# An edge lookup with a 4-block table and PSUM one-hots, and memory rows as the moving operand

**Profiler page.** One profiled execution on the slowest core, in us unless ns is written; L12 is line 12 of the kernel. 1 busy time (PEld: TensorE's weight loads), 2 busy tenths in 40 slices (PEclk: granted clock), 3 DMA queues, 4 the chain that ended last, 5 costly groups with the idle time before them and its releaser, 6 DMA issues. The chain is left out here.

```text
span 27799.5 us, 373742 instructions
## 1 busy us (share of the span) xinstructions
PE 22252.2 (80%) x110888; PEld 18756.6 (67%) x110888; DVE 18389.6 (66%) x38886; ACT 10973.8 (39%) x18916; POOL 16581.7 (60%) x12518
## 2 busy tenths in 40 slices
PE   8968888888888886444698885888876988957998
PEld 6757777777777774112487773778754887837888
DVE  5546666666666663896777774877756787744443
ACT  2336666666666652354223332233332233330000
POOL 2238888888888861000477770777743777716776
PEclk9979999999999987555555556555555555565555
DMA  0012212222222210000132220222211332303333
GB/s 23 11 33 37 37 37 37 37 37 37 37 37 37 37 27 21 6 1 8 56 90 86 86 84 20 87 87 86 86 54 47 90 88 85 88 22 93 103 103 96
DMA packets 673580, 1509.56 MB, mean 54 GB/s; under 512 B 224402, under 2 KB 301207, under 8 KB 671388
## 3 DMA queue, kind: packets, MB, share of 16 engines
q0 software_dynamic: 524288, 1116.47, 16.6%
q1 hardware_dynamic: 148252, 380.32, 4.1%
HBM read 1482.72 MB, written 6.95 MB: 54 GB/s over the span
## 5 line engine op out<-in xcount | busy, mean ns | idle before, releaser
L2219 POOL DMA_INDIRECT fm_ring<-in_table,fm_rowsT x8192 | 8769.2, 1070 | 3573.4 <-issue 2390.6
L1569 POOL DMA_INDIRECT f_from_src<-source_table,f_src_row x4096 | 7148.7, 1745 | 1331.0 <-issue 1313.0
L1819 PE MATMUL bank<-f_spread,f_is_low 128*128 128x320 f32 x32768 | 5501.8, 331 | 1174.9 <-DVE f_spread L1701 1174.0
L2414 DVE SCALAR_TENSOR_TENSOR fm_acc<-fm_spread,fm_wt,fm_acc 128x1024 f32<-128x1024 f32 x4064 | 5002.6, 1282 | 1881.7 <-ACT fm_spread L2570 1733.6
L1819 PEld LDWEIGHTS bank<-f_spread,f_is_low 128*128 128x128 f32 x32768 | 5316.5, 206 | 1237.8 <-issue 1237.8
L2733 PEld LDWEIGHTS bank<-fm_mix,fm_ring 128*128 128x128 f32 x16384 | 4449.0, 321 | 1064.4 <-DMA fm_ring<-in_table,fm_rowsT 452.7
L2733 PE MATMUL bank<-fm_mix,fm_ring 128*128 128x8 f32 x16384 | 4386.1, 341 | 381.3 <-DMA fm_ring<-in_table,fm_rowsT 337.0
L2735 PE MATMUL bank<-fm_mix,fm_ring 128*128 128x8 f32 x16384 | 4574.0, 353 | 0.0
L2735 PEld LDWEIGHTS bank<-fm_mix,fm_ring 128*128 128x128 f32 x16384 | 4322.2, 322 | 0.0
L1755 ACT ACTIVATE f_is_low<-f_apart,f_one 128x512 fp32r<-128x512 f16 x4096 | 2963.6, 724 | 2222.6 <-PE bank L1819 1782.2
L2570 ACT ACTIVATE fm_spread<-bank 128x512 f32<-128x512 f32 x4096 | 2218.5, 594 | 3092.4 <-PE bank L2779 2222.8
(11 more groups left out here) (388 smaller groups left out, 26190.5 us busy)
## 6 DMA issues: line engine op xcount, KB each, us to landing
f_low_row<-dst_bits SPq DMA_DIRECT2D x256, 512.0 KB
f_high_row<-dst_bits SPq DMA_DIRECT2D x256, 512.0 KB
fm_ring<-in_table,fm_rowsT POOLq DMA_INDIRECT x8192
g_adj<-in_adj SPq DMA_DIRECT2D x64, 1024.0 KB, 5.2
f_from_src<-source_table,f_src_row POOLq DMA_INDIRECT x4096
fm_stacked<-fm_parts SPq DMA_DIRECT2D x96, 64.0 KB, 2.0
f_w<-in_experts_w SPq DMA_DIRECT2D x4, 1152.0 KB
out<-x_resident SPq DMA_DIRECT2D x1, 4096.0 KB, 16.2
```

The costliest lines, as they stand in the source:

```text
L1569: pool.indirect_dma_start(out=from_src[k][:, c, :], out_offset=None, in_=scratch[0][:, :], in_offset=bass.IndirectOffsetOnAxis(ap=src_row[ ...
L1819: last = pe.matmul(region(b), is_low[r][:, b * P:(b + 1) * P], spread[c // TOGETHER % 2][:, q, c % TOGETHER, :, :].rearrange("p h f -> p ( ...
L2219: pool.indirect_dma_start(out=ring[k % RING][:, j, :], out_offset=None, in_=io["table"][:, :], in_offset=bass.IndirectOffsetOnAxis(ap=rows ...
L2414: dve.scalar_tensor_tensor(out=acc[w % 2][:, cc, :], in0=spread[n % AHEAD][:, :], scalar=wt[:, c, d:d + 1], in1=acc[w % 2][:, cc, :], op0= ...
```

**Timings so far.**

| what | value |
|---|---|
| median of 3 runs | 27763.92 us |
| the profiled execution, its own time | 27801.31 us |
| its span in the trace | 27799.5 us |
| granted TensorE clock, mean of the span | 0.686 |
| busy: TensorE matmul, weight load | 22252.2, 18756.6 us |
| busy: VectorE, ScalarE, GpSimd | 18389.6, 10973.8, 16581.7 us |
| edge loop: gathers on GpSimd | 4096, 1745 ns each |
| memory loop: gathers on GpSimd | 8192, 1070 ns each |

**Task.**

```python
# layer 2, edges (the self loops, one per token, are added behind the edge sums)
h = (x_flat @ W_gat).reshape(M, HEADS, NUM_EXPERTS)
a_src, a_dst = (h * att_src).sum(-1), (h * att_dst).sum(-1)
e = leaky_relu(a_src[src] + a_dst[dst], 0.2)
ee = exp(e - e_max[dst])
denom = segment_sum(ee, dst, M)
agg = segment_sum(h[src] * (ee / denom[dst])[:, :, None], dst, M)
...
# layer 8, memory: 8 heads, 16 rows of keys_table and values_table per token and head
scores, indices = product_key_top16(x @ Wq_pk, pk_keys)
w = softmax(scores)                                   # (tokens, 8, 16)
k = (keys_table[indices] * w[..., None]).sum(-2)      # (tokens, 8, 128)
v = (values_table[indices] * w[..., None]).sum(-2)
x = x + causal_attention(x @ Wq, k, v) @ Wo
```

**Patch.** In the edge loop the target is split at 9 bits instead of 10: 4 blocks of near one-hots, 64 far places. The table holds two float32r parts in place of three bfloat16 splits (128 rows out in place of 96), and one-hots, masked rows and the folding operand are float32r. Each half batch takes 4 comparisons on VectorE and 4 matmuls per group, before 8 and 8. The far one-hots that the spread multiplications read lie in PSUM, in the bank that held the second buffer of looked-up target values; one such buffer is left, and a select waits for the scores of the batch before it.

In the memory loop the mixing weights become the stationary operand (32 columns: 8 heads at one of 4 places, zeros elsewhere) and the gathered row the moving one (256 columns). Four rounds accumulate into one bank, which ScalarE then copies, TensorE transposes and ScalarE lays into the keys and values. The mixing weights are made in 8 parts per tile instead of 4, each by 4 instructions. Two work tiles of the ranking share memory with another tile, with waits for it.

```diff
-    LOW = 1024
-    BLOCKS, HIGH = LOW // P, TOKENS // LOW
-    SPLITS = 3
-    STACKED = SPLITS * HIGH * HEADS
+    STACKED = PARTS * FAR * HEADS
...
-                table = sbl("table", [P, BLOCKS, SPLITS, HIGH, HEADS], BF16)
+                table = sbl("table", [P, NEAR_BLOCKS, PARTS, FAR, HEADS], F32R)
-                hot = [sbl(f"hot{h}", [P, BLOCKS, WIDE], BF16) for h in range(2)]
-                masked = [sbl(f"masked{g}", [STACKED, GROUP], BF16) for g in range(GROUPS)]
-                is_high = [sbl(f"is_high{k}", [P, BATCH, FAR]) for k in range(2)]
+                hot = [sbl(f"hot{h}", [P, NEAR_BLOCKS, WIDE], F32R) for h in range(2)]
+                masked = [sbl(f"masked{g}", [STACKED, GROUP], F32R) for g in range(GROUPS)]
...
-                look, ad_bank = core.bank[4:6], core.bank[6:8]
+                look, ad_bank = core.bank[4:6], core.bank[6]
+                is_high = [core.bank[7][:, k * BATCH * FAR:(k + 1) * BATCH * FAR].rearrange("p (c h) -> p c h", h=FAR)
+                           for k in range(2)]
...
-                            for b in range(BLOCKS):
+                            for b in range(NEAR_BLOCKS):
                                 last = dve.tensor_scalar(hot[half][:, b, :], low_row[k][:, half * WIDE:(half + 1) * WIDE],
                                                          lane[:, b:b + 1], None, ALU.is_equal)
...
-                                for b in range(BLOCKS):
+                                for b in range(NEAR_BLOCKS):
                                     last = pe.matmul(look[g][0:STACKED, :],
                                                      table[:, b, :, :, :].rearrange("p q h f -> p (q h f)"),
                                                      hot[half][:, b, g * GROUP:(g + 1) * GROUP],
-                                                     start=(b == 0), stop=(b == BLOCKS - 1))
+                                                     start=(b == 0), stop=(b == NEAR_BLOCKS - 1))
...
                             if half == 0:
-                                pe.wait_ge(s_feat, START + m * FEAT + 2)
+                                pe.wait_ge(s_feat, START + m * FEAT + FEAT + 2)
...
-    QUARTERS = 4
+    QUARTERS = 8
...
-            mix = [sb(f"mix{b}", [P, QTOKENS, H]) for b in range(2)]
+            mix = [sb(f"mix{b}", [P, QROUNDS, GROUP, STRIP]) for b in range(2)]
+            summed = sb("summed", [P, KV])
...
-                def keep_quarter(T, q):
...
+                def keep(n):
+
+                    act.wait_ge(s_acc, START + (n + 1) * TURNS + RING)
+                    if n:
+                        act.wait_ge(s_qw, START + q_uses["flip", n - 1] + 1)
+                    act.activation(summed[:, :], kv_bank[:, 0:KV], ACT.Copy).then_inc(s_kept, 1)
+
+                def place_sums(n):
...
+                    for to, half, done in ((kT[:, :, at:at + many], 0, s_kc), (vT[:, :, first:first + many], 1, s_vc)):
+                        last = act.activation(to.rearrange("p h (b j) -> p j b h", j=GROUP),
+                                              q_bank[:, half * P:(half + 1) * P].rearrange("p (j b h) -> p j b h", j=GROUP, h=H),
+                                              ACT.Copy).then_inc(done, 1)
...
+                def flip(n):
+
+                    pe.wait_ge(s_kept, START + n + 1)
+                    q_free("flip", n)
+                    for half in range(2):
+                        last = pe.transpose(q_bank[:, half * P:(half + 1) * P], summed[:, half * P:(half + 1) * P],
+                                            core.ident[:, :])
+                    last.then_inc(s_qw, 1)
...
                 def mix_rows(T, k):
 
                     Q = T * QUARTERS + k // QROUNDS
                     if k % QROUNDS == 0:
-                        pe.wait_ge(s_kc, START + Q)
-                        pe.wait_ge(s_vc, START + Q)
-                        pe.wait_ge(s_mix, START + Q + 1)
+                        pe.wait_ge(s_mix, START + 2 + (Q + 1) * TURNS)
+                    if k % TURNS == 0:
+                        pe.wait_ge(s_kept, START + T * BATCHES + k // TURNS)
                     pe.wait_ge(s_land[k % RING], (T0 + T) * (ROUNDS // RING * GROUP * 16) + (k // RING + 1) * (GROUP * 16))
                     for j in range(GROUP):
-                        token = (k * GROUP + j) % QTOKENS
-                        at = token * H
-                        w = mix[Q % 2][:, token, :]
-                        pe.matmul(kv_bank[:, at:at + H], ring[k % RING][:, j, 0:D], w, start=True, stop=True)
-                        at += QTOKENS * H
-                        last = pe.matmul(kv_bank[:, at:at + H], ring[k % RING][:, j, D:KV], w, start=True, stop=True)
+                        last = pe.matmul(kv_bank[j * STRIP:(j + 1) * STRIP, 0:KV], mix[Q % 2][:, k % QROUNDS, j, :],
+                                         ring[k % RING][:, j, :], start=(k % TURNS == 0), stop=(k % TURNS == TURNS - 1))
                     last.then_inc(s_acc, 1)
```

More of the change, by code:

```diff
@@ L1322, in edge_routed_experts @@
     GROUPS = WIDE // GROUP
-    STACKED = SPLITS * HIGH * HEADS
+    STACKED = PARTS * FAR * HEADS
     F16, F32R = mybir.dt.float16, mybir.dt.float32r
     HEADROOM = 60.0
-    assert COLS <= 512 and NEAR_BLOCKS == 4 and BLOCKS == 8 and GROUPS == 2 and STACKED == 96
+    assert COLS <= 512 and NEAR_BLOCKS == 4 and GROUPS == 2 and STACKED == P
     row_statistics(core, core.x)
@@ L1435, in _ @@
                     dve.tensor_scalar(src16[:, :], src[:, :], TOKENS - 1, None, ALU.min).then_inc(s_bits, 1)
-                    dve.tensor_scalar(bits[:, :], dst[:, :], LOW - 1, None, ALU.bitwise_and).then_inc(s_bits, 1)
+                    dve.tensor_scalar(bits[:, :], dst[:, :], NEAR - 1, None, ALU.bitwise_and).then_inc(s_bits, 1)
                     dve.wait_ge(s_bits, START + 2)
@@ L1439, in _ @@
                     dve.wait_ge(s_bits, START + 3)
-                    dve.tensor_scalar(bits[:, :], dst[:, :], LOW.bit_length() - 1, None,
+                    dve.tensor_scalar(bits[:, :], dst[:, :], NEAR.bit_length() - 1, None,
                                       ALU.logical_shift_right).then_inc(s_bits, 1)
@@ L1485, in edge_routed_experts @@
                 highs_i = sbl("highs_i", [P, FAR], I32)
-                lane_i, stack_i = sbl("lane_i", [P, BLOCKS], I32), sbl("stack_i", [P, 3], I32)
+                lane_i, stack_i = sbl("lane_i", [P, NEAR_BLOCKS], I32), sbl("stack_i", [P, 3], I32)
                 numbers, highs = sbl("numbers", [P, NEAR], F16), sbl("highs", [P, FAR], BF16)
-                lane, stack = sbl("lane", [P, BLOCKS]), sbl("stack", [P, 2])
-                pick = sbl("pick", [P, HEADS], BF16)
-                table = sbl("table", [P, BLOCKS, SPLITS, HIGH, HEADS], BF16)
-                rest = sbl("rest", [P, BLOCKS, HIGH, HEADS])
+                lane, stack = sbl("lane", [P, NEAR_BLOCKS]), sbl("stack", [P, 2])
+                pick = sbl("pick", [P, HEADS], F32R)
+                table = sbl("table", [P, NEAR_BLOCKS, PARTS, FAR, HEADS], F32R)
+                rest, kept = sbl("rest", [P, NEAR_BLOCKS, FAR, HEADS]), sbl("kept", [P, NEAR_BLOCKS, FAR, HEADS], I32)
                 sixty, one = sbl("sixty", [P, 1]), sbl("one", [P, 1])
@@ L1505, in edge_routed_experts @@
                 is_low = [sbl(f"is_low{r}", [P, NEAR], F32R) for r in range(RING)]
-                numbers_i = hot[0][:, 0, :].bitcast(I32)
+                numbers_i = parts[0][:, :, :, :].rearrange("p q c f -> p (q c f)")[:, 0:NEAR].bitcast(I32)
                 spread = [sbl(f"spread{r}", [P, PARTS, TOGETHER, FAR, F], F32R) for r in range(2)]
@@ L1596, in _ @@
                         then(dve.tensor_scalar(stack_i[:, 1:2], stack_i[:, 0:1], 2, None, ALU.logical_shift_right))
-                        then(dve.tensor_scalar(stack_i[:, 1:2], stack_i[:, 1:2], HIGH - 1, None, ALU.bitwise_and))
+                        then(dve.tensor_scalar(stack_i[:, 1:2], stack_i[:, 1:2], FAR - 1, None, ALU.bitwise_and))
                         then(dve.tensor_scalar(stack_i[:, 2:3], stack_i[:, 0:1], HEADS - 1, None, ALU.bitwise_and))
@@ L1601, in _ @@
                         then(dve.tensor_scalar(pick[:, :], highs[:, 0:HEADS], stack[:, 1:2], None, ALU.is_equal))
[L1602 to L1606, removed]
+                        whole = target[:, :, 0:HEADS].rearrange("p (h b) f -> p b h f", b=NEAR_BLOCKS)
+                        then(dve.tensor_copy(rest[:, :, :, :], whole))
+                        then(dve.tensor_scalar(kept[:, :, :, :], rest[:, :, :, :].bitcast(I32), KEPT_BITS, KEPT_BITS,
+                                               ALU.logical_shift_right, ALU.logical_shift_left))
+                        then(dve.tensor_copy(table[:, :, 0, :, :], kept[:, :, :, :].bitcast(F32)))
+                        then(dve.tensor_tensor(table[:, :, 1, :, :], rest[:, :, :, :], kept[:, :, :, :].bitcast(F32),
+                                               ALU.subtract))
```

(68 more changed lines are left out.)

4 lines of the change are left out of this document (3 added, 1 removed).

**Outcome.** The edit saved 8.8% of the run time.

The changed kernel took 25326.28 us, the median of 4 runs (25290.66 to 25336.38), against 27763.44 us before (4 runs). The ratio is 0.9119, 95% interval 0.9103 to 0.9135: 2437 us less, where 1714 were forecast. The profiled execution took 25290.66 us with a span of 25288.9. The range held it with 26 us to spare at its fast end.

A forecast was written before the change was run, and what follows sets the result against it. The prediction took GpSimd to bound both loops: 27764 less 1300 us in the edge loop and 400 us in the memory loop, about 26050 us. Range 25300 to 27000 us.

The forecast's parts named there:

- The pace of the edge loop before: Edge loop: GpSimd sets the pace, its gathers and issue filling about 6920 of 7000 us, stretched by VectorE's spread and comparisons.
- Which part frees GpSimd: Edge loop: with far one-hots in PSUM the spread reads one SBUF operand, so GpSimd runs through it.
- The comparisons: Edge loop: half as many f_hot comparisons, outputs twice as wide, perhaps 0.65 us each, 5 us per batch.
- The hold-ups left to the gathers: Edge loop: some 5 us per batch, besides 20 us for sixteen gathers and 2 us of turnover on GpSimd.
- the term for a batch: Edge loop: a batch falls from 33.2 to 28 us; 256 x 5.1, about 1300 us saved.
- friction: Edge loop: unitemized allowance that leaves a batch at 28 us, where GpSimd needs 27 and TensorE near 25.
- the forecast 25 us: Edge loop: TensorE, at 28.5 us of 33.2, loses half its lookup matmuls and lands near 25 us per batch.
- The memory loop: Memory loop: TensorE leaves the path and GpSimd bounds it, saving some 400 us over all four stages.
- the higher clock: Memory loop: passes over 256 columns keep TensorE's array streaming, raising its clock above 0.52; the streaming edge loop has 0.91.
- the prediction's 1.12: Memory loop: TensorE time in us per token for the old kernel's four passes, 4 x 0.279.
- The way to a slower kernel: Memory loop: clock stays 0.52, a 256-column pass costs 0.84 us; 3500 us outweigh the edge gain, 30000 us; slower 0.09.

**Why the prediction was right in direction and short in size.**

**The pace of the edge loop before: right.** The prediction held that GpSimd's gathers set it, stretched by VectorE. Before, gathers filled 6920 of 7000 us; a free one takes 0.94 us, and about three per batch took over 3 us. Together these lost some 11 us of a batch's 33.2 (410 us in the 36 batches between 4000 and 5200 us). Afterwards no gather took over 2.0 us, and a batch takes 25.45 us. **The main cause of the measured gain is that these long holds are gone, so that GpSimd no longer sets the pace: the edge part alone measured 1944 us of the 2437.**

**Which part frees GpSimd: wrong as the one cause.** The prediction gave the freeing from the spread to the far one-hots in PSUM. The mechanism is there: with the lookup of before put back and the one-hots in PSUM, every gather that started half a microsecond into four spread multiplications took 0.95 us, where all took 6.0 in the kernel before, and the kernel took 25856 us. But with the smaller lookup and the one-hots left in SBUF it took 25264 us, as little as with both. What a batch's gathers lose, 16 times their mean above 0.944 us, tells the same: 12.9 us before, 5.2 with the PSUM one-hots alone, 3.0 with the smaller lookup alone, 0.7 with both, and 5.5 with the smaller lookup alone in bfloat16. In the finished kernel the PSUM placement brings no measurable time. By which of its properties the smaller lookup ends the long holds under SBUF multiplications stays open: the format and the moment at which the gathers start changed together.

**The comparisons: price right, hold-up wrong.** They were put at 0.65 us each and measured 0.69 (2.74 us for four). The hold-ups left to the gathers were put at 5 us per batch; they are 16 x (0.99 - 0.944) = 0.7 us. About 5 us is what the sixteen old bfloat16 comparisons cost when they are put back. Those hold a gather to their end (4.08 us for one of 0.94); the float32r ones, at 0.69 us beside 0.41 for 1024 elements, add 0.45 us to one that starts under them.

The Trainium skill, "SBUF — State Buffer", section SBUF: two separate sides, says that GpSimd and VectorE share a port pair as an exclusive lock: whichever starts first holds it for its whole instruction. On VectorE's side that is an operation in a 2-port mode, or one with two SBUF inputs against a GpSimd operation that reads SBUF. The bfloat16 comparisons agree with the hold, though not with who gets it: the gather of 4.08 us had started 0.7 us before them. The SBUF multiplications agree only in some cases: in the kernel with the smaller lookup and SBUF one-hots three gathers finished within 5.69 us of them, two of these in 1.1 us each.

**The size: the term for a batch was mis-sized.** GpSimd was put at 27 us of a batch, TensorE near 25, and the batch with friction at 28. GpSimd needs 16 x (0.99 + 0.30) = 20.6 us and waits for VectorE, so TensorE sets 25.45: 24.5 us of work and 0.93 us of waits. The 2.6 us too many, over 256 batches, are the 650 us that the forecast missed on this loop. TensorE's limit is narrow: with half of the remaining lookup matmuls, 2.05 us, left out, a batch still takes 25.0 us. With the lookup of before it takes 27.7 us, and the kernel 530 us more.

That TensorE came out near the forecast 25 us is in part luck. Its groups before, 2000 to 9000 us (211 batches):

```profile
L1819 PE MATMUL bank<-f_spread,f_is_low 128*128 128x320 f32 x26991 | 4535.0, 331 | 976.0 <-DVE f_spread L1701 976.0
...
L1789 PE MATMUL bank<-f_hot,f_table 128*96 128x512 bf16 x6752 | 1525.8, 379 | 12.4 <-DVE f_hot L1621 12.1
...
L1804 PE MATMUL bank<-f_pick,f_masked 96*128 96x4 bf16 x3376 | 145.3, 165 | 0.0
```

The lookup fell from 7.2 to 4.1 us per batch, not by half. The selects rose from 0.7 to 1.9 us. Neither was in the forecast, and nor was what outweighed them: the sums fell from 21.5 to 19.3 us per batch with no change to them. TensorE no longer waited for the spread (976 us before, none now), and its granted clock was 1.00 where it had been 0.91. The range held the time by 26 us, and no step of the working gives its fast end.

**The memory loop: right in size, but the higher clock was not what it took.** 400 us were forecast and about 486 measured. TensorE did go off the path, and GpSimd's gathers fill the stretch. A higher clock was to help: 0.52 became 0.63 in a tropical stage and only 0.56 in the last. What changed is the work: a token takes two passes instead of four, and the passes of four tokens run side by side on four strips of 32 columns. A round of four tokens took 1.08 us of TensorE in the last stage, at that clock. The first and the last line of such a round's sixteen passes before:

```profile
17504.65 0.59 PE L2733 MATMUL bank<-fm_mix,fm_ring 128*128 128x8 f32 x2 [0.85 <-DMA fm_ring<-in_table,fm_rowsT]
...
17507.66 0.57 PE L2735 MATMUL bank<-fm_mix,fm_ring 128*128 128x8 f32 x2
```

That is 3.58 us, 0.90 per token; the prediction's 1.12 takes each pass at its group's busy time, in which neighbouring passes overlap. With all four tokens on one strip a round took 1.89 us, the granted clock rose to 0.84 in the tropical stage, and the kernel was as fast, 25358 us. So the strips are not needed for the time. Whether two passes on one strip at the low clock would do was not run. Either way TensorE has room under GpSimd's 1.41 us per token.

**The way to a slower kernel** was a clock that stays at 0.52 and a 256-column pass at three times the old price. The clock in the last stage did stay low, at 0.56, but the price did not come: eight such passes took 1.08 us, 0.13 each side by side, and 0.24 each on one strip at 0.86, beside 3.58 / 16 = 0.22 for an old one.

**What to carry to other kernels.**

When one engine's instructions have one usual length and a few long ones, look at what another engine runs under the long ones. Their sum per round, here 11 of 33 us, is the gain to be had until the next engine's floor. Where two parts of a change could each end such stalls, undo each by itself before crediting one. Here either freed GpSimd: the smaller lookup added to the PSUM placement gave 530 us more, because it also lowers TensorE's floor, and the placement added to the smaller lookup gave nothing. An engine that is off the path may be granted a lower clock and lose nothing by it, as TensorE was here with 0.63 on four strips beside 0.84 on one.

**What the runs showed that had not been expected.**

- A gather that meets multiplications with two SBUF operands is either delayed by some 0.85 us or held past their end: starts 0.50 and 0.51 us into four of them gave 6.00 and 1.79 us in one kernel, and starts at 0.53 or 0.54 us in another never a long one (94 of 94). With one operand in PSUM it is not delayed at all: 48 of 48 that started at 0.50 or 0.51 us took 0.95 us at most. In the kernel before, a gather starting 0.37 us before the bfloat16 comparisons ended was mostly held through the spread behind them (6.8 us).
- Comparisons with a float32r output run at 0.69 us for 1024 elements where bfloat16 takes 0.41, and hold GpSimd far less.
- A float32r lookup matmul of 512 columns costs TensorE 964.3 / 3768 = 0.256 us, a bfloat16 one 1566.6 / 6925 = 0.226, both at a granted clock of 1.00, so halving their number took 43% off their cost.
